# Two graph attention layers on one core: new step orders on every engine, q and k evicted in one pass, last pairs finished on VectorE

### Which function is being tuned?

```python
# layer 0
q, k, v = x @ Wq + bq, x @ Wk + bk, x @ Wv + bv          # heads of 32
attn = softmax(where(adj == 0, -inf, q @ k.T / sqrt(32)))
y = (attn @ v) @ Wo + bo + x
x = (y - mean(y)) * rsqrt(var(y) + 1e-5) * gamma + beta
# layer 1
q, k, v = x @ Wq.T + bq, x @ Wk.T + bk, x @ Wv.T + bv
pros = softmax(where(adj == 0, -16384, q @ k.T))
z = v
for _ in range(4):                                       # the hops
    z = 0.9 * (pros @ z) + 0.1 * v
y = x + z
out = (y - mean(y)) / sqrt(var(y) + 1e-5) * gamma + beta
```

### What was edited?

Every engine's step list gets another order, and the PSUM banks are assigned anew to fit it, with the `free` waits that follow. Normalising is split into two steps, one per graph of the pair. VectorE evicts both column blocks of q and of k in one instruction, with the bias broadcast along. All hop evictions go to ScalarE; layer 1's `xh` goes to VectorE, layer 1's k from ScalarE to VectorE and layer 0's k from VectorE to ScalarE, and VectorE evicts two transposed probability tiles of a pair where it did one. In the last two pairs VectorE does the last normalising, scale and shift of each graph itself and each graph is stored alone; in the others GpSimd scales and shifts as before.

```diff
-            def normalise(l, p):
-                if p.real:
+            def normalise(l, b, p):
+                if p.real and not (l and p.last_two):
...
-                    for b in range(2):
-                        last = nc.vector.tensor_scalar(dst[:, b, :], y[:, b, :], mv[l][:, b, 0:1], rstd[l][:, b:b + 1],
-                                                       ALU.subtract, ALU.mult)
-                    last.then_inc(done.sem, 1)
+                    nc.vector.tensor_scalar(dst[:, b, :], y[:, b, :], mv[l][:, b, 0:1], rstd[l][:, b:b + 1],
+                                            ALU.subtract, ALU.mult).then_inc(done.sem, 1)
+            def finish(b, p):
+                if p.last_two:
+                    n = p.number - Q.number + 1
+                    dve.wait_ge(rstd_s[1].sem, rstd_s[1].at(p))
+                    dve.wait_ge(st_s.sem(p), st_s.at(p - 2))
+                    nc.vector.scalar_tensor_tensor(out=o_t[p.parity][:, b, :], in0=y1[p.parity][:, b, :],
+                                                   scalar=mv[1][:, b, 0:1], in1=row[:, GA1, :],
+                                                   op0=ALU.subtract, op1=ALU.mult).then_inc(scaled_s[b], 1)
+                    dve.wait_ge(scaled_s[b], n)
+                    nc.vector.scalar_tensor_tensor(out=o_t[p.parity][:, b, :], in0=o_t[p.parity][:, b, :],
+                                                   scalar=rstd[1][:, b:b + 1], in1=row[:, BE1, :],
+                                                   op0=ALU.mult, op1=ALU.add).then_inc(end_s[b], 1)
 # save_q (save_k likewise, with one tensor_tensor)
-                    for c in range(C):
-                        if l:
-                            last = nc.vector.tensor_scalar(qT[l][:, c, :], ps_q[l][:, c * T:(c + 1) * T],
-                                                           b1_col[:, 0, c:c + 1], None, ALU.add)
...
+                    raw = ps_q[l][:, :].rearrange("p (c t) -> p c t", c=C)
+                    if l:
+                        last = nc.vector.tensor_tensor(qT[l][:, :, :], raw, along(b1_col[:, 0, :]), ALU.add)
+                    else:
+                        last = nc.vector.scalar_tensor_tensor(out=qT[l][:, :, :], in0=raw, scalar=SCALE,
+                                                              in1=along(bq0s[:, :]), op0=ALU.mult, op1=ALU.add)
 # store
+                if p.last_two:
+                    for b in range(2):
+                        sp.wait_ge(end_s[b], p.number - Q.number + 1)
+                        sp.dma_start(out[p.number * 2 + b], o_t[p.parity][:, b, :]).then_inc(st_s.sem(p), 16)
 # TensorE, step(t) after: the part that runs from the probabilities of layer 0 to its output
+                turn_probs(0, 0, 1, t - 2)
...
+                values(0, 0, t - 1)
+                values(0, 1, t - 1)
+                attend(0, t - 2)
+                attend(1, t - 2)
...
+                hop(2, 1, t - 5)
+                hop(2, 0, t - 5)
+                scores(0, t - 1)
+                turn_hop(2, 1, t - 5)
+                turn_hop(2, 0, t - 5)
+                output(0, t - 2)
+                output(1, t - 2)
+                hop(3, 1, t - 5)
+                hop(3, 0, t - 5)
...
+                turn_probs(1, 0, 0, t - 4)
...
 # ScalarE, the head of its step(t) after
+                exp_two(1, 0, 0, 0, t - 4)
+                save_hop(1, 1, t - 5)
+                save_hop(1, 0, t - 5)
+                exp_two(1, 0, 1, 0, t - 4)
                 save_pT(0, 1, 0, t - 2)
+                save_pT(0, 0, 0, t - 2)
+                save_pT(0, 0, 1, t - 2)
+                exp_two(1, 1, 0, 1, t - 3, masked=True, turned=True)
+                exp_two(1, 1, 1, 0, t - 3, masked=True)
                 save_oh(t - 2)
...
```

More of the change, by code:

```diff
@@ L45, in real, with last_two @@
         return 0 <= self.number < PAIRS
+    @property
+    def last_two(self):
+        return PAIRS - 2 <= self.number < PAIRS
     def is_(self, number):
@@ L154, in two_layers @@
         F = [bank(f"psF{i}") for i in range(4)]
[L155 to L163, removed]
+        ps_q = [F[3], F[2]]
+        ps_k = [F[1], F[0]]
+        ps_v = [F[1], F[0]]
+        ps_T = [[[F[0], F[2]], [F[3], F[2]]],
+                [[F[0], F[3]], [F[2], F[1]]]]
+        ps_av, ps_wo, ps_x1 = F[3], F[2], F[2]
+        ps_h = [[F[3], F[2]], [F[1], F[3]], [F[2], F[0]], [F[1], F[3]]]
+        ps_u = [[F[1], F[0]], [F[1], F[2]], [F[0], F[1]], [F[1], F[3]]]
+        ps_fold_bo, ps_fold = F[3], F[1]
         qr = [count(f"q{l}_ready", 2) for l in range(2)]
@@ L194, in two_layers @@
         ve_s = [count(f"var_eps{l}_done") for l in range(2)]
-        xn_s = count("xn_done")
-        on_s = count("out_normed")
+        xn_s = [count(f"xn{b}_done") for b in range(2)]
+        on_s = [count(f"out{b}_normed") for b in range(2)]
         z_s = over_jb("hop_saved")
@@ L227, in two_layers @@
         fold_s = sem("folds_saved")
+        scaled_s = [sem(f"last_scaled{b}") for b in range(2)]
+        end_s = [sem(f"last_out{b}") for b in range(2)]
         block = ctx.enter_context(nc.Block())
@@ L236, in both, with along @@
             return r.broadcast_to([128, 2, D])
+        def along(r):
+            return r.unsqueeze(2).broadcast_to([128, C, T])
         @block.sync
@@ L284, in step @@
                 load_xt(t + 2)
-                store(t - 6)
+                store(t - 5)
                 load_x(t + 1)
                 load_adj(t + 2)
-            run(step, 0, PAIRS + 6)
+            run(step, 0, PAIRS + 5)
             for p in (Q, R):
-                sp.wait_ge(st_s.sem(p), st_s.at(p))
+                sp.wait_ge(st_s.sem(p), st_s.at(p) + 16)
         @block.tensor
@@ L400, in turn_x1 @@
                 if p.real:
-                    pe.wait_ge(xn_s.sem, xn_s.at(p))
+                    for b in range(2):
+                        pe.wait_ge(xn_s[b].sem, xn_s[b].at(p))
                     for kc in range(C):
@@ L445, in step @@
             def step(t):
-                free((z_s[2][0], t - 5))
-                hop(3, 0, t - 5)
-                free((mx[1][1][0], t - 3), (mx[0][1][0], t - 2))
-                scores(0, t - 1)
-                free((v_s[0], t - 1), (hT_s[1][1], t - 5))
-                turn_probs(1, 0, 1, t - 4)
+                free((z_s[1][1], t - 5), (pT_s[0][1][1], t - 2))
+                turn_probs(0, 0, 1, t - 2)
+                free((z_s[1][0], t - 5), (hT_s[1][0], t - 5), (z_s[0][0], t - 5), (z_s[3][0], t - 6), (k_s[0], t - 1))
@@ new lines, in step @@
+                values(0, 0, t - 1)
+                values(0, 1, t - 1)
+                free((pT_s[0][1][0], t - 2))
+                attend(0, t - 2)
+                attend(1, t - 2)
+                free((pT_s[0][0][0], t - 2), (k_s[1], t - 3), (z_s[0][1], t - 5))
+                hop(2, 1, t - 5)
+                free((pT_s[0][0][1], t - 2), (z_s[1][1], t - 5))
+                hop(2, 0, t - 5)
+                free((mx[1][0][0], t - 3), (mx[0][0][1], t - 2))
+                scores(0, t - 1)
@@ L452, in step @@
+                if t.is_(1):
+                    pe.wait_ge(q_s[0].sem, q_s[0].at(P0))
+                    pe.wait_ge(v_s[0].sem, v_s[0].at(P0))
+                    folds()
+                free((v_s[0], t - 1), (z_s[1][0], t - 5))
+                turn_hop(2, 1, t - 5)
                 free((hT_s[2][1], t - 5))
[L453 to L456, removed]
+                turn_hop(2, 0, t - 5)
@@ L457, in step @@
+                free((hT_s[2][0], t - 5), (pT_s[0][0][1], t - 2))
                 output(0, t - 2)
                 output(1, t - 2)
-                free((pT_s[1][0][0], t - 4), (hT_s[3][0], t - 5))
+                free((ol_s, t - 2), (pT_s[0][1][0], t - 2), (hT_s[1][1], t - 5))
                 hop(3, 1, t - 5)
+                free((z_s[2][1], t - 5))
+                hop(3, 0, t - 5)
+                free((z_s[2][0], t - 5), (hT_s[2][1], t - 5), (pT_s[0][0][0], t - 2))
+                turn_probs(1, 0, 0, t - 4)
@@ L461, in step @@
+                free((y_s, t - 2), (hT_s[2][0], t - 5))
+                turn_probs(1, 1, 0, t - 4)
+                free((hT_s[3][1], t - 5), (ol_s, t - 2))
+                turn_probs(1, 0, 1, t - 4)
+                free((hT_s[3][0], t - 5), (z_s[2][1], t - 5), (v_s[0], t - 1))
+                turn_probs(1, 1, 1, t - 4)
+                free((pT_s[1][0][0], t - 4), (z_s[2][0], t - 5), (hT_s[2][1], t - 5), (pT_s[0][0][0], t - 2))
+                values(1, 0, t - 3)
                 free((pT_s[1][0][1], t - 4))
@@ L480, in step @@
-                hop(1, 0, t - 4)
-                keys(0, 1, t)
[L482 to L488, removed]
@@ L489, in step @@
-                if t.is_(2):
+                free((pT_s[1][1][1], t - 4), (hT_s[3][0], t - 5), (z_s[2][1], t - 5), (v_s[0], t - 1))
+                if t.is_(1):
+                    pe.wait_ge(fold_s, 3)
+                keys(0, 0, t)
+                values(1, 1, t - 3)
```

(182 more changed lines are left out.)

62 lines of the change are left out of this document (8 added, 54 removed).

### Where does the old version spend its time?

The page is one execution under the profiler, slowest core; times in us unless marked ns, Lnnn a source line. Parts: engine busy times, 40 slices in busy tenths (PEclk is TensorE's granted clock), DMA queues, the critical chain, the costliest instruction groups (busy, mean ns, idle before and its releaser), DMA issues. The chain is left out here.

```text
span 842.4 us, 33223 instructions
## 1 busy us (share of the span) xinstructions
PE 784.4 (93%) x11544; PEld 712.4 (85%) x11544; DVE 716.7 (85%) x3409; ACT 679.4 (81%) x2634; POOL 554.3 (66%) x421
## 2 busy tenths in 40 slices
PE   5789999999999999999999999999999999998883
PEld 4678999889889988988899889888988988897661
DVE  4578888899898888999988899898888999988655
ACT  3559988888898888888988888898888888989450
POOL 0236656667676776666777767676777676768566
PEclk9889999999999999999999999999999999999987
DMA  7101100010011111101111110011111101110001
GB/s 221 30 23 46 29 27 15 3 46 20 29 46 46 47 46 47 44 5 46 47 46 47 46 46 26 24 46 46 46 47 46 45 10 40 47 33 28 14 14 63
DMA packets 33219, 34.18 MB, mean 41 GB/s; under 512 B 2336, under 2 KB 28832, under 8 KB 33056
## 3 DMA queue, kind: packets, MB, share of 16 engines
q1 hardware_dynamic: 33056, 32.06, 12.8%
HBM read 23.67 MB, written 8.39 MB: 38 GB/s over the span
## 5 line engine op out<-in xcount | busy, mean ns | idle before, releaser
L590 ACT ACTIVATE ex<-sm,nmax 128x128 f32<-128x128 f32 x1024 | 398.0, 394 | 27.9 <-DVE nmax L738 27.6
L933 POOL TENSOR_TENSOR pr<-ex,rec 128x1024 f32<-128x1024 f32 x128 | 243.4, 1912 | 126.9 <-DVE rec L747 126.6
L738 DVE CUSTOM_DVE_ANT_0 sm<-psS,mask 128x128 f32<-128x128 f32 x1024 | 229.5, 284 | 6.8 <-PE psS L362 6.5
L590 ACT ACTIVATION_READ_ACCUMULATOR ex<-sm,nmax 128x1 f32 x1024 | 197.3, 193 | 0.0
L372 PE MATMUL psF<-ident,pr 128*128 128x128 f32 x1024 | 150.0, 280 | 5.5 <-issue 3.0
L599 ACT ACTIVATE pT<-psF 128x512 f32<-128x512 f32 x224 | 126.3, 593 | 30.6 <-PE psF L372 26.4
L372 PEld LDWEIGHTS psF<-ident,pr 128*128 128x128 f32 x1024 | 116.5, 143 | 17.4 <-issue 11.6
L313 PE MATMUL psF<-xh,w_hi 128*128 128x256 f32 x512 | 115.3, 307 | 14.2 <-DVE w_lo L677 7.5
L380 PE MATMUL psF<-pT,z 128*32 128x128 f32 x3072 | 110.5, 276 | 3.6 <-DVE z L840 2.7
L313 PE MATMUL psF<-xh,w_lo 128*128 128x256 f32 x512 | 104.2, 286 | 0.0
L313 PE MATMUL psF<-xl,w_hi 128*128 128x256 f32 x512 | 104.1, 285 | 0.0
(11 more groups left out here) (67 smaller groups left out, 1496.2 us busy)
## 6 DMA issues: line engine op xcount, KB each, us to landing
xt_in<-in_x_t SPq DMA_DIRECT2D x32, 256.0 KB, 3.5
x_in<-in_x SPq DMA_DIRECT2D x32, 256.0 KB, 3.1
out<-o_t SPq DMA_DIRECT2D x32, 256.0 KB, 2.2
adj_in<-in_adj SPq DMA_DIRECT2D x32, 128.0 KB, 2.9
w_raw<-in_w SPq DMA_DIRECT2D x7, 256.0 KB, 4.6
row<-in_rows SPq DMA_DIRECT2D x1, 768.0 KB, 6.5
ident<-in_ident SPq DMA_DIRECT2D x1, 64.0 KB, 3.8
col<-in_cols SPq DMA_DIRECT2D x1, 7.0 KB, 3.9
```

The lines of the kernel that those rows point to most:

```text
L590: e = nc.scalar.activation(ex[l][:, b, h, :], sm[l][:, b, h, :], ACT.Exp, scale=-1.0, bias=nmax[l][:, b, h:h + 1], accum_out=tot[l][:, b, ...
L738: last = nc.vector.tensor_tensor_reduce(sm[l][:, b, h, :], psS[:, o:o + N], mask[p.parity][:, b, :], -1.0, BIG, ALU.add, ALU.min, nmax[l][ ...
L933: nc.gpsimd.tensor_tensor(pr[l][:, b, :, :], ex[l][:, b, :, :], rec[l][:, b, :].unsqueeze(2).broadcast_to([128, H, N]), ALU.mult).then_inc ...
```

### What were the times without the change?

| | us | share of the span |
|---|---|---|
| profiled execution, its own time | 844.29 | |
| its span | 842.4 | |
| TensorE matmul busy | 784.4 | 93% |
| TensorE weight load busy | 712.4 | 85% |
| VectorE busy | 716.7 | 85% |
| ScalarE busy | 679.4 | 81% |
| GpSimd busy | 554.3 | 66% |

### What was predicted before the run?

The prediction took TensorE to bound the steady state, leaving only its idle time to win. From 841.3 us it took 3.5 for the end and 5 for the steady part, giving 833 us, range 823 to 845.

### Did it help?

Change in run time: -3.1%.

The changed kernel takes 815.86 us (median of four, 815.37 to 817.31), the kernel before in the same comparison 841.65: 0.9689 of it, with an interval of 0.9661 to 0.9718. That is 3.1% or 25.8 us faster.

What follows compares the result with a forecast made beforehand.

Steps and rivals of the forecast that it cites:

- what binds: Steady state: TensorE is the limit, busy 117.73 of 120 us with unchanged instructions, so only the idle 2% can be won.
- where the steady gain lies: Output projection: TensorE's wait for `ol`, 20 times and 9.1 us between 240 and 720 us, should shrink.
- the cap: Steady steps: the wait for `ol`, about 0.46 us in each, is worth 12 us at most over some 26 steps.
- half of it: Steady steps: about half of the possible gain, 5 us, was counted, since every other producer-to-consumer distance is new too.
- why the wait would go: Between `attend` and `output`: hops, scores and two hop transposes, with two pairs of exponentials before `oh`, should shrink the wait.
- the end: After the last `rstd`: four VectorE passes of about 0.42 us ready the last half near 836.2, 3.5 us less.
- The way to a slower kernel: Two new TensorE waits of 0.46 us in 26 to 31 steps: 12 us net lost, 850 us; slower had chance 0.22.

### Why was the prediction wrong?

**What made the kernel faster.** In each step of the kernel before, VectorE's normalising of layer 1 met GpSimd's pass on the probabilities and took 2.27 us instead of 0.73. `ol`, the low part of layer 0's attention output, which VectorE makes from ScalarE's high part `oh`, came late for that, and TensorE stood at the output projection. Moving that one line behind `ol` in VectorE's list, and nothing else, took 13.8 to 17.6 us of the 25.8 (827.1 us beside 843.3, ratio 0.9814). Putting the collision back into the changed kernel took it to 855.5 us. A second, smaller wait, of the first hop's back transpose for two evictions on VectorE, came to light behind the first: with both removed by moving three lines on VectorE, the old TensorE list ran its step (from one `oh` to the next) in 23.42 us, the changed kernel in 23.41, the kernel before in 24.28.

**Right: what binds, and where the steady gain lies.** I said that TensorE is the limit, that its instructions stay, and that only its waits can be won, above all the one for `ol`. In the kernel before TensorE was busy for 117.73 of 120 us, in the changed kernel for all 120, and with q and k evicted in two instructions again it still was, at 817.4 us.

**Wrong: the cap.** I took the recorded idle time, 0.46 us in a step, as the most that there was to win, 12 us over 26 steps. This is the step that failed: with the whole cap the sum would still have been 841.3 - 12 - 3.5 = 825.8 us, 10 above the measured time. The step became 0.87 us shorter. The recorded figure leaves out two things. A wait also costs the overlap between followers: at the output projection the distance from start to start fell from 1.05 to 0.36 us once the wait was gone, so it had cost 0.69. And a wait that ends within the modelled end of the matmul ahead leaves no idle time at all: eight transposes and the gap behind them took 1.07 us, which the profile calls busy, where they need 0.87 (half of the 1.73 us that sixteen take in the changed kernel). The count of 26 steps matters less: 26 times 0.87 are 22.6 us, and from the first `oh` to the last the 31 steps lost 24.7.

The page "Perfetto Trace Analysis" of the Trainium skill (section "Identifying the Most-Contended Engine") bears on this: it calls the matmul busy share no good measure of how close TensorE is to its roofline, and takes the share of peak FLOPs and the busy share of weight loads instead. The trace agrees: matmuls were busy for 98.1% of the time, and yet 3.6% of the step could be won, while weight loads were busy for 107.91 us of 120 and went to 111.66, by 3.5%.

**Wrong: half of it.** I counted about half of the cap, 5 us, because I couldn't tell whether other distances would turn into waits. The whole wait went, and no new one came that shows in the steady stretch.

**Wrong: why the wait would go.** I put it down to two things, the hops, scores and transposes that the new order has between `attend` (the attention product that `oh` is evicted from) and the output projection, and how soon ScalarE gets to `oh`. Neither did it. The old order has hops, scores and transposes there too: from the start of `attend` to that of the projection it took 4.76 us before, 4.12 without the wait, and 3.40 in the changed kernel. And `oh` starts 1.20 us behind the start of `attend` in both. ScalarE had `oh` ready at 487.07 in the kernel before, and VectorE began `ol` only at 489.21. So that the wait shrank, as forecast, was luck as far as my reason goes. What lay between was in the profile: one operation on one shape at 1138 ns in layer 1 and 407 ns in layer 0. It was in my own sum for the end as well, where the last pair's normalising takes 2.68 us beside GpSimd; that of the pair before it, with GpSimd idle, takes 0.72:

```profile
832.33 0.72 DVE L825 TENSOR_SCALAR o_t<-y,mv,rstd 128x256 f32<-128x256 f32 x2
```

**Right: the end, as far as shown.** I forecast 3.5 us less from four VectorE passes of 0.42 us in place of GpSimd's; they took 0.48 each. From the end of the last `rstd` (the reciprocal root for the normalising) to the end of the span the time fell from 8.0 to 4.15 us. With the end alone in the kernel before it was 4.1, and the total fell by 2.3 us (0.8 to 3.8), so that the whole 3.5 came off the total isn't shown.

**The way to a slower kernel** (two new waits of 0.46 us in each step) didn't come true. But it was near: the changed lists with the normalising in its old place, and GpSimd's scaling of the output behind the probabilities, took 855.5 us, 1.5% more than the kernel before. The same collision cost 1.27 us in each step there, where the whole change had won 0.87. Those lists leave TensorE less to do between `attend` and the projection, which may be why; no run tested that by itself.

**What stays open.** The kernel before with the three lines moved and the end on VectorE took 819.2 us (ratio 0.9717, 0.9682 to 0.9752), the whole change 815.9 (0.9689, 0.9661 to 0.9718). The intervals overlap, and the executions that were traced have spans of 814.9 and 815.4 us; whether a rest of some 2 us is real is open. The filling of the pipeline wasn't taken apart either: the first `oh` comes at 32.6 to 34.1 us in the five kernels traced with TensorE's old list, and at 36.9 to 38.5 in the three with the new one. So the new order begins later, and no run shows which part of it does that. Nor has any run the normalising ahead of `ol` without the collision; by the rows of the kernel before, `ol` would then have ended at 488.35, a microsecond before the projection could start.

### What carries over to other kernels?

Where the engine that sets the pace works in order, look for the producer that its repeated wait names, then for what that producer did in the microseconds before; the cause here was two engines away, in a pass that GpSimd had only just been released to start. Compare the mean of one instruction form over all the places where it stands: two means for one shape, here 1138 and 407 ns, are a reason to look for a collision, and its cure may be one line's place. The recorded idle time of TensorE was less than what both waits here were worth (0.46 for 0.69 us, none for 0.20); the distance from start to start, beside the same pair of instructions where nothing waits, gives the price.

### What did the runs show of the hardware?

VectorE's normalising (subtract and multiply by a column, 128x256, from on-chip memory to on-chip memory) doesn't run slower beside GpSimd's pass on 128x1024 elements: it stands still. In the kernel before, one of the two halves in 2.27 us takes 0.36, and the other lasts until GpSimd is done and 0.14 us longer; the longest one measured took 2.12 us. In the changed kernel a half that starts 0.37 us before the end of such a pass takes 0.52 and ends 0.15 us behind it (493.82 and 493.67). So its time goes by what GpSimd still has to do. GpSimd loses almost nothing: its pass takes 1.96 us there, and 1.90 at 481.51 in the kernel before, where no normalising runs beside it.

The page "SBUF — State Buffer" of the Trainium skill (section "SBUF: two separate sides") describes such a case as an exclusive lock on a port pair that VectorE and GpSimd share: who starts first has it for the whole instruction, and the other waits. It says this of VectorE operations in a two-port mode or with two inputs from SBUF, and no run here shows which of these the normalising is. The times here agree with the lock: the half that starts behind GpSimd's pass ends just behind it, in the kernel before and in the changed one, and the two halves take 2.26 us again where the collision was put back.
